# Moving a block's eight transposes behind token tile 1 of the second product

### What does this kernel compute?

```python
norm = _layernorm(x) * (1.0 + scale[:, None]) + shift[:, None]
norm = jnp.where(m, norm, 0.0)
fwd = _ssm_fallback(norm, ssm_w1, ssm_b1, ssm_w2, ssm_b2)   # gelu(u @ w1 + b1) @ w2 + b2
bwd = jnp.flip(_ssm_fallback(jnp.flip(norm, axis=1), bwd_w1, bwd_b1, bwd_w2, bwd_b2), axis=1)
ssm_out = jnp.where(m, fwd + bwd, 0.0)
x = x + gate_msa[:, None] * ssm_out
...
ff_norm = _layernorm(x) * (1.0 + scale_mlp[:, None]) + shift_mlp[:, None]
h = jax.nn.gelu(ff_norm @ ff_w1 + ff_b1, approximate=True)
ff_out = h @ ff_w2 + ff_b2
return x + gate_mlp[:, None] * ff_out
```

### What was edited?

In every step but the last, TensorE's eight transposes of the next block are issued after the token tile of the second product that they stood in front of: tile 1 in most steps, tile 2 in step 1. The same instructions run, with the same waits, on the same buffers; the order of all other engines is as it was.

```diff
                 for c in range(HC):
                     first_product(i, q, f, c)
+                    for t in tiles_after[c]:
+                        second_product(i - 1, 1 - q, fprev, t, first=second)
                     if c == (2 if second else 1) and not last:
                         transposes(i + 1)
-                    for t in tiles_after[c]:
-                        second_product(i - 1, 1 - q, fprev, t, first=second)
```

### What does the profiler show before the change?

How to read it: one execution, slowest core, us unless ns; L and a number is a source line. 1 busy time by engine, 2 the same in 40 slices (tenths; PEclk the granted TensorE clock), 3 DMA queues, 4 the chain that set the end, 5 groups by cost and what they waited for, 6 DMA issues and landing times.

```text
span 218.3 us, 3691 instructions
## 1 busy us (share of the span) xinstructions
PE 209.3 (96%) x1325; PEld 183.9 (84%) x1325; DVE 173.8 (80%) x362; ACT 133.6 (61%) x233; POOL 114.6 (52%) x82
## 2 busy tenths in 40 slices
PE   7859999999999999999999999999999999999994
PEld 2437688799899989899989999899999999899993
DVE  3499995998979797899999798877888787554745
ACT  3357857485756749496497758494857667444600
POOL 1296663747264562947755553646474654424420
PEclk9999999999999999999999999999999999999999
DMA  5999680000000000000000000020202001020205
GB/s 178 277 374 354 196 275 22 0 3 2 0 0 3 0 2 2 0 0 0 3 0 0 0 3 0 2 101 0 96 0 96 0 17 80 0 96 0 96 3 192
DMA packets 7421, 13.48 MB, mean 62 GB/s; under 512 B 1136, under 2 KB 4592, under 8 KB 7408
## 3 DMA queue, kind: packets, MB, share of 16 engines
q1 hardware_dynamic: 7408, 13.31, 17.7%
HBM read 9.12 MB, written 4.19 MB: 61 GB/s over the span
## 4 chain that ended last, share of the span: by engine, by line
PE 83%; DVE 7%; DMA 3%; ACT 2%; POOL 2%; issue 1%; SPq 1%; DVEq 0%; POOLq 0%
PE ps_o L687 40%; PE ps_h L668 36%; PE ps_n L655 6%; DMA adab<-ada_b 3%; DVE g_lo L464 1%; DVE norm L452 1%; DVE n_lo L459 1%; ACT xhat L354 1%; POOL norm L271 1%; ACT n_hi L361 1%; DVE xhat L505 1%; POOL norm L275 1%; PE ps_n L687 1%; DVE stats L433 1%; DVE nmr L446 0%
## 5 line engine op out<-in xcount | busy, mean ns | idle before, releaser
L366 ACT ACTIVATE ps_h<-ps_h,b1s 128x512 f32<-128x512 f32 x64 | 42.0, 655 | 59.5 <-PE ps_h L668 59.3
L687 PE MATMUL ps_o<-w_hi,g_hi 128*128 128x256 f32 x252 | 72.3, 287 | 0.4 <-DVE g_lo L464 0.4
L687 PE MATMUL ps_o<-w_hi,g_lo 128*128 128x256 f32 x252 | 71.3, 283 | 0.0
L687 PE MATMUL ps_o<-w_lo,g_hi 128*128 128x256 f32 x252 | 71.3, 283 | 0.0
L250 POOL TENSOR_TENSOR gated<-gated,gateb 128x512 f32<-128x512 f32 x30 | 38.8, 1294 | 53.9 <-DVE gated L471 53.6
L464 DVE TENSOR_TENSOR g_lo<-ps_h,g_hi 128x512 fp32r<-128x512 f32 x64 | 43.8, 687 | 23.1 <-ACT g_hi L369 23.0
L668 PE MATMUL ps_h<-n_hi,w_hi 128*128 128x512 f32 x128 | 50.5, 394 | 0.6 <-ACT n_hi L361 0.6
L668 PE MATMUL ps_h<-n_hi,w_lo 128*128 128x512 f32 x128 | 50.7, 396 | 0.0
L687 PEld LDWEIGHTS ps_o<-w_hi,g_hi 128*128 128x128 f32 x252 | 48.1, 191 | 2.9 <-DVE g_lo L464 1.0
L687 PEld LDWEIGHTS ps_o<-w_lo,g_hi 128*128 128x128 f32 x252 | 48.2, 191 | 1.6
L687 PEld LDWEIGHTS ps_o<-w_hi,g_lo 128*128 128x128 f32 x252 | 48.1, 191 | 0.0
(11 more groups left out here) (57 smaller groups left out, 175.6 us busy)
## 6 DMA issues: line engine op xcount, KB each, us to landing
X<-x SPq DMA_DIRECT2D x7, 512.0 KB, 7.5
y<-X SPq DMA_DIRECT2D x7, 512.0 KB, 2.6
w<-ff_w SPq DMA_DIRECT2D x4, 256.0 KB, 6.3
adaw<-ada_w SPq DMA_DIRECT2D x3, 256.0 KB, 5.9
X<-x SPq DMA_DIRECT2D x2, 256.0 KB, 2.9
w<-ssm_w SPq DMA_DIRECT2D x2, 256.0 KB, 8.1
w<-bwd_w SPq DMA_DIRECT2D x2, 256.0 KB, 8.1
adaw<-ffada_w SPq DMA_DIRECT2D x1, 512.0 KB, 7.8
```

Source lines behind the costliest of these rows:

```text
L366: nc.scalar.activation(ps_h[:, c, :], ps_h[:, c, :], func, bias=b1s[:, f * HC + c:f * HC + c + 1]).then_inc(s_gelu, 1)
L687: ins = nc.tensor.matmul(dst, g[:, c, t * P:(t + 1) * P], w[:, c, :], start=(c == 0 and n == 0), stop=(c == HC - 1 and n == 2))
```

### What were the times without the change?

| what | value |
|---|---|
| time, median of 3 runs | 219.68 us (219.6 to 220.82) |
| span of the profiled execution | 218.3 us |
| TensorE matmul busy (PE) | 209.3 us (96%) |
| VectorE busy (DVE) | 173.8 us (80%) |
| ScalarE busy (ACT) | 133.6 us (61%) |
| GpSimd busy (POOL) | 114.6 us (52%) |
| granted TensorE clock, mean | 1.000 |
| chain that ended last, by engine | PE 83%, DVE 7%, DMA 3% |

### What happened to the run time?

New time over old: 1.0064, so slower.

Over 16 runs of each, the kernel with the change takes 221.49 us (220.53 to 222.27) and the kernel before 219.94 us (219.23 to 221.62): ratio 1.0064, 95% interval 1.0047 to 1.0081, by which the change costs 1.4 us (1.0 to 1.8).

What follows compares the result with a forecast made beforehand. The prediction took TensorE to bound the kernel, busy for 209.3 us of the 218.3 us span. Its losses, 1.0 + 0.5 + 0.5 = 2.0 us, added to the time before gave 221.7 us, with 220.3 to 222.8 us as the range.

Steps and rivals of the forecast that it cites:

- ordinary steps lose nothing: ScalarE, ordinary steps: n_hi starts about 1.1 us later, and 1.10 us of idle time before GELU 3 swallows it.
- step 1 costs about 1.0 us: End of step 1: the last g_lo already ends last, TensorE having waited 0.44 us; plus about 1.0 us.
- the two weight-rounding steps cost about 0.5 us each: Steps where ScalarE splits second-layer weights: g_lo would end at 90.3, TensorE wants it at 89.82; about 0.5 us each.
- the sum is these 2.0 us: Whole kernel: 1.0 + 0.5 + 0.5 = 2.0 us slower, since TensorE gives nothing back later.
- the forecast of 221.7 us: Whole kernel: 221.7 us, range 220.3 to 222.8; faster by over 1% 0.03, within 1% 0.57, slower by over 1% 0.40.
- the way named to no slowdown: VectorE's row scaling, 1.94 us in step 1, runs clear of GpSimd's work and takes less, the wait shrinks: about 220.2 us.

### Why was the prediction right in its mechanism and too high in its sum?

The main cause: the transposes stand one token tile later, which takes 1.43 us, ScalarE's `n_hi` then waits for them, and the normalisation, GELU 2 and GELU 3 behind it in the same queue, and VectorE's last `g_lo`, are late. Where ScalarE has no idle time to take this up, TensorE waits for `g_lo` at the head of the next step. That happens in step 1 and in the two steps in which ScalarE also rounds weights, three of the fourteen steps whose transposes move, and they bear the whole loss: with the transposes moved in step 1 alone the kernel was 0.45% slower, with all but step 1 moved 0.34%, and with those three steps left as before the ratio was 0.999 (0.9969 to 1.0012).

- That ordinary steps lose nothing, because ScalarE's 1.10 us of idle time ahead of GELU 3 swallows the delay of `n_hi` (1.1 us): right. After the change this idle time is gone and GELU 3 follows directly, and TensorE waits for nothing in those steps.
- That step 1 costs about 1.0 us: right. TensorE's wait there grew from 0.44 to 1.45 us, and moving this step's transposes alone cost 220.69 - 219.78 = 0.9 us in the runs and 1.00 us in the trace.
- That the two weight-rounding steps cost about 0.5 us each: right. They grew from 12.16 and 12.17 us to 12.72 and 12.66 us. With the rounding moved behind GELU 3, and step 1 left as before, both ran at 12.14 us, which shows that the rounding was what had used up the idle time.
- That the sum is these 2.0 us, with nothing given back by TensorE: this step failed, on the high side. An ordinary step became shorter, 12.14 instead of 12.16 us, worth 166.02 - 165.23 - 1.05 = -0.26 us after step 1. This brings the sum read from the traces to 1.80 us. The runs give 1.4 us (1.0 to 1.8), so 2.0 us lies above them; the 0.4 us between trace and runs is at the edge of the interval, and its cause stays open. At like mean granted clock (0.996 or more) the runs come nearer to the trace: five with the change average 221.35 us, and eleven of the kernel before, measured beside the experiments, 219.59 us. These two groups were not run together, so the 1.76 us between them are only an indication.
- That the forecast of 221.7 us comes within 0.2 us of the measured 221.49 us: in part luck. It stood on a time before of 219.68 us, the median of three runs, and the 16 runs gave 219.94 us.
- That the scaling of the rows might run clear of GpSimd and shorten the wait, the way named to no slowdown: in step 1 it shortened from 1.94 to 1.81 us only, far too little.

This account by itself falls short in one place. Putting GELU 3 ahead of the normalisation, and the last `g_lo` ahead of the scaling, in step 1 was to give back the whole 1.45 us. It did remove that wait, but a wait of 1.02 us appeared one step later and the kernel stayed at 1.008. The normalisation, pushed back by 1.6 us, delays VectorE's scaling and GpSimd's shift and bias. VectorE's residual waits for that bias, and behind it in VectorE's queue stands `nmr`, for which the next block's normalisation idled 1.44 us. Moving the weight rounding behind GELU 3 likewise left 0.21 us of wait in the step behind, where `nmr` came 0.43 us later than before. A second path, through the queues of GpSimd and VectorE, carries the delay into the next step; no run cut that path to measure it by itself.

### What carries over to other kernels?

When a result is produced later on a saturated engine, follow it through the queues of its consumers and count the idle time in each kind of step by itself, the first step and those with extra work above all: three special steps of fourteen made the whole loss here. A delay that is moved out of one queue may come back one block later through another engine, so look at the step behind before counting the gain. And an idle time shown ahead of one instruction is not the whole lengthening of a step (0.32 us of idle time went with 0.56 us here): measure from a mark to the same mark in the next step.

### What was not expected of the hardware?

In both orders the matmul behind the eight transposes takes about 0.08 us longer: before, the first 256-column matmul behind them took 0.36 us instead of 0.28; after, the first 512-column one took 0.47 us instead of 0.40. Where the transposes follow a 256-column matmul instead of a 512-column one, their eight weight loads took 0.90 us instead of 1.02. An ordinary step was 0.02 us shorter for the order alone; what made it so was not tried.

VectorE's masked residual took 1.67 us in ordinary steps and 2.78 us where GpSimd's 2.54 us of weight subtraction ran beside it: in the kernel before, one of its four instructions took 1.59 us there. The Trainium skill, in "SBUF — State Buffer", section "SBUF: two separate sides", says that a VectorE operation with two SBUF inputs and a GpSimd operation that reads SBUF take one shared port pair in turn, each holding it for a whole instruction. The 2.78 us agree with that. In ordinary steps GpSimd's power of 1.18 us ran beside the residual, which still took 1.67 us, so not every GpSimd instruction beside it made it longer.
